# Moving the gated layers' new state to VectorE, and taking roots of four tiles at once

### What is the reference?

```python
def gru_cell(a, h, W_ih, W_hh, b_ih, b_hh):
    i_r, i_z, i_n = split(a @ W_ih.T + b_ih, 3)
    h_r, h_z, h_n = split(h @ W_hh.T + b_hh, 3)
    r, z = sigmoid(i_r + h_r), sigmoid(i_z + h_z)
    n = tanh(i_n + r * h_n)
    return (1.0 - z) * n + z * h

def block2(hv, e, src, dst, ...):
    for t in range(2):
        msgs = concatenate([hv[dst], hv[src], e], axis=1) @ W_msg[t] + b_msg[t]
        a = segment_sum(msgs, dst, num_nodes)
        hv = gru_cell(a, hv, W_ih[t], W_hh[t], b_ih[t], b_hh[t])
    return hv

def layernorm(x):
    m, v = x.mean(-1), x.var(-1)
    return (x - m) / sqrt(v + 1e-5)
```

### What does the change do?

The new state of a tile is made by VectorE in three passes over the whole tile, two tiles behind, right after the argument of tanh; `rz`, `m`, `d` and `n_t` hold whole tiles. In layer 4 the residual is added there too, and centring is two tiles behind instead of four. GpSimd only gathers. The scaling of the state by the degree is done one tile ahead. The load of the edge features into `bT` counts on its own semaphores, for which TensorE waits. `xc` has four buffers; the sums of squares of four tiles are collected in `v4`, and the inverse root is taken of all four at once, in every fourth iteration.

```diff
-        work = {n: two(n, [P, NPP * D]) for n in ("z", "z2", "za", "xc", "sq", "hs")}
+        work = {n: two(n, [P, NPP * D]) for n in ("z", "z2", "za", "sq", "hs")}
+        xc = four("xc", [P, NPP * D])
         out_w = two("out_w", [P, NPP * DS])
-        rz = two("rz", [P, HN, 2 * D])
-        d2_t, d3_t, m_t, d_t, n_t = (two(n, [P, HN, D]) for n in ("d2", "d3", "m", "d", "n_t"))
+        rz = two("rz", [P, NPP, 2 * D])
+        d2_t, d3_t = two("d2", [P, HN, D]), two("d3", [P, HN, D])
+        m_t, d_t, n_t = (two(n, [P, NPP, D]) for n in ("m", "d", "n_t"))
+        v4, u4, w4, y4 = (sb(n, [P, SLOTS * NPP]) for n in ("v4", "u4", "w4", "y4"))
         st_t = two("st_t", [P, 6, NPP])
...
+        bt_ld = own_four("bt_ld")
...
-        LD = (1, 2, 1, 2, 2, 1)
+        LD = (1, 2, 1, 1, 1, 1)
...
-        GZ, GVAR, GNORM = 4, 5, 6
+        GSTATE, GVAR, GNORM = 2, 3, 6
...
-                        sp.dma_start(bT[a.r][D:D + AT, :], aux_tab[bass.ds(a.no * AT, AT), :]).then_inc(ld[a.r], 16)
+                        sp.dma_start(bT[a.r][D:D + AT, :], aux_tab[bass.ds(a.no * AT, AT), :]).then_inc(bt_ld[a.r], 16)
...
-                late = {0: 2, 3: 0, 4: 3}.get(l, 2)
+                late = {0: 2, 3: 0, 4: 4}.get(l, 2)
...
-                                sp.wait_ge(g_new, gru_base(l) + a.no * 2 + 2)
+                                sp.wait_ge(g_new, state_base(l) + a.no + 1)
...
-                def new_state(n, g):
-                    u, q, r = gru_base(l) + 2 * n + g, n % 2, n % SLOTS
-                    half = slice(g * HN, (g + 1) * HN)
-                    out = z_t if l in LN else o_t
-                    pool.wait_ge(n_act, u + 1)
-                    nc.gpsimd.tensor_tensor(d_t[g][:, :, :], pair_t[r][:, half, 0:D], n_t[g][:, :, :],
-                                            ALU.subtract).then_inc(g_diff, 1)
-                    pool.wait_ge(g_diff, u + 1)
-                    nc.gpsimd.tensor_tensor(m_t[g][:, :, :], d_t[g][:, :, :], rz[g][:, :, D:2 * D],
-                                            ALU.mult).then_inc(g_scaled, 1)
-                    if g == 0 and n >= 2:
-                        if l in LN:
-                            pool.wait_ge(n_centred, ln_base(l) + n - 1)
-                        else:
-                            pool.wait_ge(stored[q], 16 * (BT * l + n // 2))
-                    pool.wait_ge(g_scaled, u + 1)
-                    nc.gpsimd.tensor_tensor(out[q][:, half, :], m_t[g][:, :, :], n_t[g][:, :, :], ALU.add
-                                            ).then_inc(g_new, 1)
-                    if l not in LN and g == 1:
-                        pool.wait_ge(g_new, u + 1)
-                        pool.sem_inc(finished, 1)
-
-                for n in range(TILES + (3 if l in GRU else 0)):
-                    if n < TILES:
-                        gather(n)
-                    if l in GRU and n >= 3:
-                        for g in range(2):
-                            new_state(n - 3, g)
+                for n in range(TILES):
+                    gather(n)
...
                                     act.wait_ge(g_mm, u + 1)
-                                    if not (peeled(b.no) and b.no < 1):
-                                        act.wait_ge(g_scaled, u - 1)
-                                    nc.scalar.activation(rz[g][:, :, :], psG[g][:, :, 0:2 * D], ACT.Sigmoid
+                                    half = slice(g * HN, (g + 1) * HN)
+                                    if not b.early:
+                                        act.wait_ge(g_scaled, state_base(l) + b.no - 1)
+                                    nc.scalar.activation(rz[b.q][:, half, :], psG[g][:, :, 0:2 * D], ACT.Sigmoid
                                                          ).then_inc(gates, 1)
                                     act.wait_ge(n_pre, u + 1)
-                                    if not (peeled(b.no) and b.no < 1):
-                                        act.wait_ge(g_new, u - 1)
-                                    nc.scalar.activation(n_t[g][:, :, :], d2_t[g][:, :, :], ACT.Tanh
+                                    if not b.early:
+                                        act.wait_ge(g_new, state_base(l) + b.no - 1)
+                                    nc.scalar.activation(n_t[b.q][:, half, :], d2_t[g][:, :, :], ACT.Tanh
                                                          ).then_inc(n_act, 1)
                             if l in LN:
-                                square(tile_at(i, k, GZ))
-                    pipeline(act, body, GZ if l in LN else 1)
+                                square(tile_at(i, k, GSTATE))
+                    pipeline(act, body, GSTATE if l in LN else 1)
...
-                V.scalar_tensor_tensor(xc_t[a.q][:, :, :], st[:, 0, :].rearrange("p (j a) -> p j a", a=1)
+                V.scalar_tensor_tensor(xc_t[a.r][:, :, :], st[:, 0, :].rearrange("p (j a) -> p j a", a=1)
                                        .to_broadcast([P, NPP, D]), -1.0 / D, z[:, :, :], ALU.mult, ALU.add
                                        ).then_inc(n_centred, 1)
 
             def variance(l, a):
                 n = ln_base(l) + a.no
                 dve.wait_ge(n_squared, n + 1)
-                V.tensor_reduce(st_t[a.q][:, 2, :], sq_t[a.q][:, :, :], AX.X, ALU.add).then_inc(n_var, 1)
-
-            def inverse_root(l, a):
-                st, k = st_t[a.q], [0]
-                v, y, u = st[:, 3, :], st[:, 1, :], st[:, 4, :]
+                out = v4[:, a.r * NPP:(a.r + 1) * NPP] if l in GRU else st_t[a.q][:, 2, :]
+                V.tensor_reduce(out, sq_t[a.q][:, :, :], AX.X, ALU.add).then_inc(n_var, 1)
+
+            def inverse_roots(group):
+
+                k = [0]
 
                 def link(ins):
                     k[0] += 1
                     ins.then_inc(newton, 1)
-                    dve.wait_ge(newton, a.no * NEWTON + k[0])
-
-                dve.wait_ge(n_var, ln_base(l) + a.no + 1)
-                link(V.tensor_scalar(v, st[:, 2, :], 1.0 / D, EPS, ALU.mult, ALU.add))
-                link(V.tensor_scalar(u.bitcast(i32), v.bitcast(i32), 1, None, ALU.arith_shift_right))
+                    dve.wait_ge(newton, group * NEWTON + k[0])
+
+                v, u, w, y = v4[:, :], u4[:, :], w4[:, :], y4[:, :]
+                link(V.tensor_scalar(w, v, 1.0 / D, EPS, ALU.mult, ALU.add))
+                link(V.tensor_scalar(u.bitcast(i32), w.bitcast(i32), 1, None, ALU.arith_shift_right))
                 link(V.tensor_scalar(y.bitcast(i32), u.bitcast(i32), -1.0, float(0x5f3759df), ALU.mult, ALU.add))
                 for _ in range(3):
                     link(V.tensor_tensor(u, y, y, ALU.mult))
-                    link(V.scalar_tensor_tensor(st[:, 5, :], u, -0.5, v, ALU.mult, ALU.mult))
-                    link(V.scalar_tensor_tensor(y, st[:, 5, :], 1.5, y, ALU.add, ALU.mult))
+                    link(V.scalar_tensor_tensor(u, u, -0.5, w, ALU.mult, ALU.mult))
+                    link(V.scalar_tensor_tensor(y, u, 1.5, y, ALU.add, ALU.mult))
+
+            def new_state(l, a):
+                t, q = state_base(l) + a.no, a.q
+                dve.wait_ge(n_act, 2 * t + 2)
+                V.tensor_tensor(d_t[q][:, :, :], pair_t[a.r][:, :, 0:D], n_t[q][:, :, :], ALU.subtract
+                                ).then_inc(g_diff, 1)
+                dve.wait_ge(g_diff, t + 1)
+                V.tensor_tensor(m_t[q][:, :, :], d_t[q][:, :, :], rz[q][:, :, D:2 * D], ALU.mult
+                                ).then_inc(g_scaled, 1)
+                dve.wait_ge(g_scaled, t + 1)
+                if l in LN:
+                    V.tensor_tensor(d_t[q][:, :, :], m_t[q][:, :, :], n_t[q][:, :, :], ALU.add).then_inc(g_new, 1)
+                    dve.wait_ge(g_new, t + 1)
+                    dve.wait_ge(res_ld[a.r], 16 * (a.step + 1))
+                    V.tensor_tensor(z_t[q][:, :, :], d_t[q][:, :, :], res_t[a.r][:, :, :], ALU.add
+                                    ).then_inc(z_ready, 1)
+                else:
+                    if not a.early:
+                        dve.wait_ge(stored[q], 16 * (BT * l + a.pair))
+                    V.tensor_tensor(o_t[q][:, :, :], m_t[q][:, :, :], n_t[q][:, :, :], ALU.add).then_inc(g_new, 1)
+                    dve.wait_ge(g_new, t + 1)
+                    dve.sem_inc(finished, 1)
 
             def normalise(l, a):
                 n, st = ln_base(l) + a.no, st_t[a.q]
                 if l == 1:
                     o = os_t[a.q][:, :, 0:D]
                     V.tensor_copy(os_t[a.q][:, :, D], of_tile(s_big, a.no, NPP))
-                V.tensor_tensor(o, xc_t[a.q][:, :, :], st[:, 1, :].rearrange("p (j a) -> p j a", a=1)
+                rstd = y4[:, a.r * NPP:(a.r + 1) * NPP] if l in GRU else st[:, 1, :]
+                V.tensor_tensor(o, xc_t[a.r][:, :, :], rstd.rearrange("p (j a) -> p j a", a=1)
                                 .to_broadcast([P, NPP, D]), ALU.mult).then_inc(finished, 1)
 
             for l in range(LAYERS):
```

(51 more changed lines are left out.)

### What did one profiled run look like?

How to read it: one execution, slowest core, us unless ns; L and a number is a source line. 1 busy time by engine, 2 the same in 40 slices (tenths; PEclk the granted TensorE clock), 3 DMA queues, 4 the chain that set the end, 5 groups by cost and what they waited for, 6 DMA issues and landing times.

```text
span 5777.8 us, 93945 instructions
## 1 busy us (share of the span) xinstructions
PE 5097.8 (88%) x26495; PEld 3892.7 (67%) x26495; DVE 4299.8 (74%) x8795; ACT 1505.8 (26%) x3042; POOL 3962.3 (69%) x4233
## 2 busy tenths in 40 slices
PE   4667999999997888879999999898989898969998
PEld 3455666666665666657777777776667676657776
DVE  5554555589998999975555555468888888879999
ACT  1221000012222222223333333233333333322222
POOL 2335777677776777757777777766666666657776
PEclk9878999999999999989999999999999999989999
DMA  3554444344443433322222222222222222223333
GB/s 102 142 142 118 107 107 107 97 140 145 146 146 104 98 96 96 96 73 64 64 64 66 65 64 64 60 67 75 72 77 73 75 75 75 75 71 106 109 109 99
DMA packets 568256, 538.80 MB, mean 93 GB/s; under 512 B 339216, under 2 KB 339860, under 8 KB 568068
## 3 DMA queue, kind: packets, MB, share of 16 engines
q1 hardware_dynamic: 473958, 440.58, 25.1%
q0 software_dynamic: 94208, 97.28, 9.7%
HBM read 349.79 MB, written 187.77 MB: 93 GB/s over the span
## 4 chain that ended last, share of the span: by engine, by line
DVE 24%; PE 22%; issue 11%; POOL 9%; DVEq 2%; ACT 1%; DMA 1%; ACTq 0%; POOLq 0%; SPq 0%
POOL rows L1620 9%; PE psB L2056 7%; PE psG L2069 7%; PE psG L2071 6%; DVE oh L1857 5%; DVE oh L1860 3%; DVE st_t L1867 2%; DVE st_t L1892 2%; PE psA L2050 2%; DVE st_t L1893 1%; DVE st_t L1894 1%; DVE d L1925 1%; DVE z L1940 1%; DVE st_t L1876 1%; DVE z L1977 1%
## 5 line engine op out<-in xcount | busy, mean ns | idle before, releaser
L1620 POOL DMA_INDIRECT rows<-x,src_c x1470 | 1454.2, 989 | 612.0 <-issue 438.0
L2097 PE MATMUL psA<-oh,rows 128*64 128x192 f32 (+9 forms) x7840 | 1647.0, 361 | 56.7 <-DMA rows<-xs,src_c 44.0
L2097 PEld LDWEIGHTS psA<-oh,rows 128*64 128x64 f32 (+1 forms) x7840 | 1200.9, 164 | 506.7 <-issue 115.4
L2069 PE MATMUL psG<-ra,aT 128*128 128x256 f32 x3136 | 953.9, 385 | 0.0
L2071 PE MATMUL psG<-rb,bT 83*128 83x256 f32 x3136 | 934.6, 379 | 0.0
L2056 PE MATMUL psB<-oh,rows 128*64 128x192 f32 (+4 forms) x3920 | 803.5, 361 | 2.5 <-DMA rows<-x,src_c 1.3
L1857 DVE TENSOR_SCALAR oh<-place,dst_c 128x384 f32<-128x384 f32 (+4 forms) x980 | 708.7, 786 | 13.3 <-PE psB L2056 8.9
L2056 PEld LDWEIGHTS psB<-oh,rows 128*64 128x64 f32 x3920 | 517.9, 140 | 281.2 <-issue 50.3
L1925 DVE TENSOR_TENSOR d<-rz,psG 128x256 f32<-128x256 f32 x392 | 164.0, 418 | 677.7 <-ACT rz L1716 677.6
L2071 PEld LDWEIGHTS psG<-rb,bT 83*128 83x128 f32 x3136 | 593.7, 189 | 85.9
L2069 PEld LDWEIGHTS psG<-ra,aT 128*128 128x128 f32 x3136 | 577.9, 189 | 103.2
(11 more groups left out here) (140 smaller groups left out, 6076.2 us busy)
## 6 DMA issues: line engine op xcount, KB each, us to landing
x<-out_w SPq DMA_DIRECT2D x196, 256.0 KB
hd<-x SPq DMA_DIRECT2D x196, 256.0 KB
x<-out_w SPq DMA_DIRECT2D x98, 260.0 KB
hd<-x SPq DMA_DIRECT2D x98, 260.0 KB
xs<-res_t SPq DMA_DIRECT2D x98, 256.0 KB, 6.3
hd<-xs SPq DMA_DIRECT2D x98, 256.0 KB
h1s<-out_w SPq DMA_DIRECT2D x98, 256.0 KB
hd<-h1s SPq DMA_DIRECT2D x98, 256.0 KB
```

Source lines behind the costliest of these rows:

```text
L1620: nc.gpsimd.indirect_dma_start(rows[r][:, k, D:D + w], None, layer_in[l], bass.IndirectOffsetOnAxis(ap=src_c[:, n * KS + k:n * KS + k + 1] ...
L2069: nc.tensor.matmul(psG[g][:, j, :], aT[b.q][:, c], RA[r2][:, :], start=True, stop=False)
L2097: ins = nc.tensor.matmul(quarter(sums, e), row, one, start=False, stop=(e == KS - 1 and g == 1), skip_group_check=True)
```

### How fast was the old version?

| | before |
|---|---|
| time, median of 3 runs (lowest to highest) | 5784.26 us (5778.36 to 5784.35) |
| the profiled execution: its own time, its span | 5779.7 us, 5777.8 us |
| PE busy | 5097.8 us (88%) |
| DVE busy | 4299.8 us (74%) |
| POOL busy | 3962.3 us (69%) |
| ACT busy | 1505.8 us (26%) |

### Did it help?

New time over old: 0.9672, so faster.

| | before | after |
|---|---|---|
| time, median of 4 runs (lowest to highest) | 5781.31 us (5777.31 to 5784.35) | 5590.71 us (5590.03 to 5593.31) |
| ratio, 95% interval | | 0.9672 (0.966 to 0.9684) |
| the profiled execution: its own time, its span | 5779.7 us, 5777.8 us | 5591.35 us, 5589.5 us |
| TensorE busy | 5097.8 us | 5049.4 us |
| VectorE busy | 4299.8 us | 4094.9 us |

The change makes the kernel 190.6 us faster.

What follows compares the result with a forecast made beforehand. VectorE was taken to bound layer 4; relieved to 10.4 us of work plus 1.5 of waits, it yields to TensorE at about 12.05 us a tile. 167 us less, minus some 20, gives 5,640 us; 5,600 to 5,725 in 8 of 10 cases.

Steps and rivals of the forecast that it cites:

- What bounds the two gated layers: Layer 3 bound by TensorE at 11.91 us a tile, layer 4 by VectorE's in-order program at 13.76; only layer 4 can gain.
- the ceiling: Layer 4 can gain at most 98 x 1.85 = 181 us before TensorE sets its pace.
- The move of the new state: VectorE in layer 4 gains three passes, 2.04 us a tile; one-hots fall from 3.7 to 2.8, writing out 0.97 to 0.7.
- The roots of four tiles: Layer 4's twelve root steps on VectorE, 3.08 us a tile, should cost about 0.65 us taken for four tiles at once.
- The sum for VectorE: Layer 4: 11.97 - 2.4 - 0.9 - 0.3 + 2.0 = 10.4 us of work a tile, plus about 1.5 us of waits.
- the allowance at the end: Some 20 us taken from the 167 us gain for late tiles, longer fill and drain, and state loads with less time.
- The way to the other side: New state waits behind tanh in VectorE's order: 3.5 us, tile 13.9 us, kernel about 5,800 us; slower given 0.04.

### Why was the prediction right in direction and too small in size?

The main cause: before, layer 4 moved at the pace of VectorE, 13.76 us a tile, and at least 2.74 us of that was time in which VectorE's instructions were held up by GpSimd's arithmetic beside them. With GpSimd's steps cut to an eighth of their width (7/8 of the new state left out), and nothing else changed in the kernel before, VectorE's work fell from 11.97 to 9.23 us a tile, layer 4 to TensorE's 11.90 us, and the kernel from 5791.56 to 5599.95 us. The reverse shows it too: GpSimd given idle products in the changed kernel took it from 5590.71 to 5753.6 us.

- **What bounds the two gated layers.** The prediction had layer 3 bound by TensorE at 11.91 us a tile and layer 4 by VectorE at 13.76. Both held: layer 3 did not move (5543 matmul records in 1100 us before and after; VectorE's work there stayed too, 568.23 and 570.95 us, as the three passes took what the other steps gave), layer 4 went to 11.90 us a tile with TensorE busy all the time, the ceiling that the prediction had set at 181 us.
- **The move of the new state.** It was costed as 2.04 us of added passes against about 0.9 us from faster one-hots and 0.3 us from writing out, a small loss that the roots would pay for. The passes cost what was said (3 x 0.69 us). The relief was mis-sized: the one-hots fell from 3.73 to 2.23 us, 1.5 us and not 0.9, because they were priced by the one-hots of the other layers, which multiply by a scale as well (5 x 0.541 = 2.7 us). And the root steps, priced at their slowed 3.08 us, take 2.11 us when GpSimd's steps are narrow, so 0.97 us of them was the same slowdown. With 0.28 us from writing out that is 2.75 us of relief against 2.07 us of passes: with the roots left at one tile, the changed kernel takes 13.09 us a tile, 0.67 us less than before.
- **The roots of four tiles.** Expected at 0.65 us a tile, measured 54.0/91 = 0.59. Put alone into the kernel before they gave 5682.08 us against 5779.81, half of the gain, since GpSimd's steps then ran into the one-hots (4.29 us a tile) instead; TensorE still waited 0.59 us a tile for the scaled state, and at a granted clock of 0.98 its own work took 12.20 us a tile. With both this and the narrow steps on GpSimd the kernel before took 5594.74 us. The changed kernel with the root of each tile taken by itself took 5712.94 us. Neither part reaches TensorE's pace alone.
- **The sum for VectorE.** Predicted 10.4 us of work and 1.5 of waits, just under TensorE. Measured 9.76 us of work. The waits that can't be used are about 1.8 us (13.09 less 11.23 with the root of each tile by itself, when VectorE is the limit), so its own pace would be near 11.6 us and the margin is small: an estimate from these figures.
- **The step that failed is the allowance at the end.** The prediction took 12.05 us a tile for TensorE's pace, 167 us less, and then took some 20 us off for late tiles, a longer fill and drain and tighter loads. Nothing of that came. 11.90 us a tile gave 173.7 us between the layer's first and last sums; no tile's scaling waited for its load (0.0 us of idle in the stretch); and the way from layer 4's last sums to layer 5's first gather got shorter by 12.2 us, not longer (51.4 to 39.3 us). Of these 12.2 us, 3.9 are a shorter pause behind the last store, whose cause is open. The shorter lag of residual and centring, two tiles in place of four, is not the main part: the kernel before with narrow steps on GpSimd, which keeps the old lags, needed 48.1 us for this way, and 41.9 us when it took the roots of four tiles at once as well. Another 2.5 us came from layer 3. From about -20 to about +15 us, and 7 us in the pace, are some 41 of the 49 us missed; the other 8 are the rounding of the forecast (5784 - 147 = 5637), 3 us less in the time of before, and 2 us between the profiled executions and the medians. That put the time below the range. The range's lower end was also left too near the forecast for a sum whose ceiling of 181 us was known.
- **The way to the other side.** The new state could have waited in VectorE's order behind tanh. Its first step waits for nothing in layer 4, as the scaling of the next tile fills that time; with the scaling put back behind the one-hots the step waited 0.48 us a tile and TensorE for the scaled state once in four tiles, 0.31 us a tile, and the kernel took 5626.0 us.
- **Not tried alone**: the own semaphores for the edge features. Both kernels with the narrow new state lack them and reach TensorE's pace, so there that pace does not need them; what they are worth in the changed kernel no run shows.

### What carries over to other kernels?

Before an instruction is priced for a new place, look at what it takes when the neighbouring engine is quiet: the same shape at 1003 and 535 ns, or one kind of step with a median of 168 ns and a mean of 332, is here a slowdown by another engine and not a cost of its own, and work moved away from that engine may pay for itself. A cut of one slowed instruction alone can give less than its row says, for the neighbour then meets the next one. Idle time of an engine in its own cycle is not room: in the three kernels here whose layer 4 VectorE mostly held (the one before, the changed one with the root of each tile by itself, and the changed one with idle products on GpSimd), 1.8 us a tile of its waiting stayed with 11.2 to 12.0 us of work, and 1.5 us more work in the changed kernel, which waited 2.1 us a tile, cost 122 us.

### What did the runs show of the hardware?

- Six products of 128x256 on GpSimd a tile, which nothing waited for, added 1.99 us a tile to VectorE's work (9.76 to 11.75 us); GpSimd was busy with them for 439.5/79.6 = 5.5 us a tile.
- Not all of VectorE's instructions are slowed by products on GpSimd. In the kernel before, the sum over the squares (128x512) ran beside one and took 0.68 us, as it does in the changed kernel, where GpSimd only gathers. Beside the idle products the step that reads PSUM kept 421 ns, while passes with two inputs in SBUF went from 685 to as much as 1046 ns and the widest one-hot (one input in SBUF and a column) from 539 to 688 ns. The Trainium skill, SBUF — State Buffer, section "SBUF: two separate sides", has VectorE take the shared pair in a 2-port mode or with two inputs in SBUF; by that rule the sum and the PSUM step are free of it, and the trace agrees for both.
- Gathers on GpSimd did not slow a root step visibly, products did. In layer 4 of the kernel before (3800 to 4880 us) the squaring step of the Newton chain took 650 ns in the mean in the 78 cases beside a product, 172 ns in the 96 beside a gather alone, and 167 ns in the 57 beside neither: together the mean of 332 ns.
- The slowdown moves: on the one-hots it is 1.5 us a tile before, 2.1 us (4.29 less 2.23) with only the roots of four tiles at once, and 0.6 us of 2.0 with the idle products, where most of it fell on the new state.
